# Batches of 424 nodes instead of 400, split row stores and a deeper table stage in a graph network kernel

**Trace summary.** One profiled execution on the slowest core, in us unless ns is written; L12 is line 12 of the kernel. 1 busy time (PEld: TensorE's weight loads), 2 busy tenths in 40 slices (PEclk: granted clock), 3 DMA queues, 4 the chain that ended last, 5 costly groups with the idle time before them and its releaser, 6 DMA issues.

```text
span 3365.2 us, 74835 instructions
## 1 busy us (share of the span) xinstructions
PE 3062.3 (91%) x20161; PEld 2577.8 (77%) x20161; DVE 2405.2 (71%) x6311; ACT 1795.0 (53%) x3665; POOL 2014.8 (60%) x2013
## 2 busy tenths in 40 slices
PE   5665799999999999799999998999999899999998
PEld 4554577777777777688888887888888788888886
DVE  7000698888888888566666665666666589999998
ACT  1111477777777777344444443444444356666666
POOL 0000776555555540477777776777777677777775
PEclk6555799999999999899999999999999999999999
DMA  5554566655656554588878776777887778887776
GB/s 162 172 171 151 158 181 180 192 164 174 189 153 194 170 168 131 164 224 225 225 222 225 222 217 189 224 222 224 226 222 225 195 202 225 222 216 216 217 214 174
DMA packets 643913, 660.03 MB, mean 196 GB/s; under 512 B 65318, under 2 KB 543335, under 8 KB 643645
## 3 DMA queue, kind: packets, MB, share of 16 engines
q1 hardware_dynamic: 579034, 526.45, 52.1%
q0 software_dynamic: 64736, 132.11, 17.5%
HBM read 426.61 MB, written 231.68 MB: 196 GB/s over the span
## 4 chain that ended last, share of the span: by engine, by line
POOL 42%; PE 19%; issue 18%; SPq 9%; DMA 6%; DVE 4%; ACT 1%; POOLq 1%; DVEq 0%; ACTq 0%
POOL rows_b L1385 41%; SPq L453 6%; PE bank L995 3%; DMA resid_rows<-fres_b 3%; PE bank L1001 2%; PE bank L1005 2%; PE bank L1011 2%; PE bank L986 2%; PE bank L1026 2%; PE bank L975 2%; PE bank L980 2%; PE bank L976 2%; SPq L457 1%; PE bank L1022 1%; POOL frows_b L957 1%
## 5 line engine op out<-in xcount | busy, mean ns | idle before, releaser
L1385 POOL DMA_INDIRECT rows_b<-y_table,idx_b x1500 | 1468.0, 979 | 618.9 <-issue 448.1
L957 POOL DMA_INDIRECT frows_b<-hs_table,fidx_b x500 | 539.4, 1079 | 669.8 <-DVE fidx_b L1097 293.9
L1591 DVE TENSOR_TENSOR pre_b<-bank,rows_b 128x512 f32<-128x512 f32 x375 | 257.7, 687 | 331.2 <-issue 237.4
L1488 PE MATMUL bank<-z_b,to_slot 128*128 128x128 f32 x3000 | 411.9, 281 | 57.5 <-DVE pre_b L1591 56.5
L1480 PE MATMUL bank<-psi_dst_s,xt_b 128*128 128x128 f32 x3000 | 404.7, 279 | 32.7 <-DMA xt_b<-xT 15.3
L1488 PEld LDWEIGHTS bank<-z_b,to_slot 128*128 128x128 f32 x3000 | 367.2, 193 | 75.8 <-issue 65.1
L1585 DVE TENSOR_SCALAR to_node<-iota_row,dloc_c,invdeg_c 128x128 f32<-128x128 f32 x1500 | 422.6, 366 | 0.0
L1541 ACT COPY agg_b<-bank 128x400 f32<-128x400 f32 x375 | 181.8, 485 | 420.6 <-PE bank L1496 420.6
L1496 PE MATMUL bank<-to_node,m_b 128*128 128x128 f32 x3000 | 397.7, 276 | 3.4 <-ACT m_b L1549 3.4
L1480 PEld LDWEIGHTS bank<-psi_dst_s,xt_b 128*128 128x128 f32 x3000 | 371.9, 195 | 35.0 <-issue 29.2
L1549 ACT ACTIVATE m_b<-pre_b 128x512 f32<-128x512 f32 x375 | 235.2, 627 | 299.4 <-DVE pre_b L1591 297.8
(11 more groups left out here) (158 smaller groups left out, 5213.6 us busy)
## 6 DMA issues: line engine op xcount, KB each, us to landing
dl_b<-dloc_d SPq DMA_DIRECT2D x375, 256.0 KB
xt_b<-xT SPq DMA_DIRECT2D x375, 200.0 KB
xT<-xnew_b SPq DMA_DIRECT2D x250, 200.0 KB
y_table<-yrow_b SPq DMA_DIRECT2D x250, 200.0 KB
fdl_b<-dloc_d SPq DMA_DIRECT2D x125, 256.0 KB, 5.2
xt_in<-in_xT SPq DMA_DIRECT2D x100, 250.0 KB, 6.3
hs_table<-hs_out SPq DMA_DIRECT2D x100, 250.0 KB
fx_b<-in_xT SPq DMA_DIRECT2D x125, 200.0 KB, 5.8
```

The lines of the kernel that those rows point to most:

```text
L957: nc.gpsimd.indirect_dma_start(frows_b[:, i.slot(AHEAD), k, :], None, hs_table, bass.IndirectOffsetOnAxis(ap=fidx_b[:, i.slot(AHEAD), k:k ...
L1385: nc.gpsimd.indirect_dma_start(rows_b[:, i.slot(UNROLL), k, :], None, table, bass.IndirectOffsetOnAxis(ap=idx_b[:, i.slot(UNROLL), k:k + 1 ...
L1488: last = nc.tensor.matmul(wide[1][:, b * D:(b + 1) * D], to_slot[:, j.slot(2), b * SLOTS:(b + 1) * SLOTS], z_b[:, j.slot(2), b * D:(b + 1) ...
L1591: v.tensor_tensor(pre_b[:, j.slot(2), :], wide[1][:, 0:K * D], rows_b[:, j.slot(UNROLL), :, :].rearrange("p k d -> p (k d)"), ALU.add).the ...
```

**Starting point.**

| | us |
|---|---|
| median of 3 runs | 3380.68 |
| lowest, highest | 3373.27, 3386.21 |
| profiled execution, time | 3367.01 |
| profiled execution, span | 3365.2 |
| TensorE matmul busy | 3062.3 (91%) |
| TensorE weight load busy | 2577.8 (77%) |
| VectorE busy | 2405.2 (71%) |
| ScalarE busy | 1795.0 (53%) |
| GpSimd busy | 2014.8 (60%) |

**Task.**

```python
def attention(x, src, dst):                      # L0
    h_src, h_dst = x @ W_src, x @ W_dst          # [50000, 8, 16]
    e = leaky_relu(h_src[src] + h_dst[dst], 0.2)
    s = einsum('ehd,hd->eh', e, attn)
    p = exp(s - segment_max(s, dst)[dst])
    alpha = p / (segment_sum(p, dst)[dst] + 1e-8)
    out = segment_sum(h_src[src] * alpha, dst) @ W_out + b_out + x
    return layernorm(out) * gamma + beta

def layers(x, src, dst):                         # L1, 3 layers
    for l in range(3):
        m = relu(concat([x[dst], x[src]]) @ psi_w[l] + psi_b[l])
        agg = segment_sum(m, dst) / max(degree, 1)
        x = relu(concat([x, agg]) @ phi_w[l] + phi_b[l]) + x
    return x @ dp_w + dp_b

x = layernorm(x + attention(x, src, dst))
x = layernorm(x + layers(x, src, dst))
```

**Modification.** The batch grows to 424 nodes, so that 118 batches cover 50,032 padded nodes; the start nodes of the four windows change with it. Row stores and loads, which now have 106 partitions, are split into one transfer of 96 partitions and one of 10, and the stores of the edge tables into 112 and 6. The table stage works on 98 tiles of 512 nodes, with six buffers instead of three, three banks of PSUM instead of two, and ScalarE instead of SyncE issuing the stores. In the attention stage the masks of a group of four batches are loaded four batches later in SyncE's program, and the two row stores count on one semaphore. Some stages run their last turn of the loop unrolled. Left out below are renamings in the general path.

```diff
-BN = 400
-BATCHES = N // BN
+BN = 424
+BATCHES = -(-N // BN)
 NBLK = BATCHES * K
 WIN = 128
-FROM = (0, 88, 184, 272)
+FROM = (0, 92, 204, 296)
 CT = 4
 CP = BN // CT
+PARTS = ((0, 96), (96, CP))
 BS = K * SLOTS
 UNROLL = 6
 AHEAD = 16
 Q = 4
 GROUPS = -(-BATCHES // Q)
 LANES = Q * K * H
-TP, TT = 125, 4
+TP, TT = 128, 4
 TN = TP * TT
-TILES = N // TN
+TILES = -(-N // TN)
+NP = TILES * TN
+assert NP >= BATCHES * BN
+TB = 6
 LAYERS = 3
 EPS = 1e-5
 BIG = 1e30
 GP = BATCHES
+TABLE_PARTS = ((0, 112), (112, GP))
 GG = K
-EC = E // TP
+EP = 125
+EC = E // EP
...
+def walk(eng, body, count, lag, reach=2, pause=None, meanwhile=None, unroll=UNROLL, short=0):
 
 
 
     first = -(-(lag + reach) // unroll)
     for off in range(first * unroll):
         body(At(0, off, count, unroll))
-    turns = count // unroll
+    turns = count // unroll - short
     for start, end in ((first, turns),) if pause is None else ((first, pause), (pause, turns)):
         if start == pause:
             meanwhile()
         with eng.Fori(start, end) as turn:
             for off in range(unroll):
                 body(At(turn, off, count, unroll))
-    for off in range(count % unroll + lag):
+    for off in range(count - turns * unroll + lag):
         body(At(0, turns * unroll + off, count, unroll))
...
-        hs_table = dram("hs_table", [N, D])
-        attT = dram("attT", [D, N])
-        resid_rows = dram("resid_rows", [N, D])
-        xT_l = [dram(f"xT_{l}", [D, N]) for l in range(LAYERS)]
-        y_table = [dram(f"y_table_{l}", [N, D]) for l in range(LAYERS)]
+        hs_table = dram("hs_table", [NP, D])
+        attT = dram("attT", [D, NP])
+        resid_rows = dram("resid_rows", [NP, D])
+        xT_l = [dram(f"xT_{l}", [D, NP]) for l in range(LAYERS)]
+        y_table = [dram(f"y_table_{l}", [NP, D]) for l in range(LAYERS)]
...
+            for lo, hi in TABLE_PARTS:
+                sp.dma_start(masks_d.rearrange("(p g) m s -> p (g m s)", g=GG)[lo:hi, :],
+                             masks[lo:hi, :, :, :].rearrange("p g m s -> p (g m s)")).then_inc(tables_out, 16)
+                sp.dma_start(dloc_d.rearrange("(p g) s -> p (g s)", g=GG)[lo:hi, :],
+                             dloc_r[lo:hi, :, :].rearrange("p g s -> p (g s)")).then_inc(tables_out, 16)
+            sp.wait_ge(tables_out, 16 * 2 * len(TABLE_PARTS))
...
-        xt_in = sb("xt_in", [D, 3, TN])
-        hs_out = sb("hs_out", [TP, 3, TT, D])
-        t_in = [sem(f"t_in{s}") for s in range(3)]
-        t_out = [sem(f"t_out{s}") for s in range(3)]
+        xt_in = sb("xt_in", [D, TB, TN])
+        hs_out = sb("hs_out", [TP, TB, TT, D])
+        t_in = [sem(f"t_in{s}") for s in range(TB)]
+        t_out = [sem(f"t_out{s}") for s in range(TB)]
         t_mm = sem("t_mm")
         t_ev = sem("t_ev")
 
         def rows_of(table, i):
             return table[bass.ds(i.n(0, TN), TN), :].rearrange("(t p) d -> p t d", p=TP)
+
+        table_p = (bank[0], bank[1], bank[5])
 
         def table_sync(sp):
             def body(i):
                 if i.live():
-                    wait(sp, t_mm, i.n(-2))
-                    sp.dma_start(xt_in[:, i.slot(3), :], xT[:, bass.ds(i.n(0, TN), TN)]).then_inc(t_in[i.slot(3)], 16)
-                k = i.back(3)
-                if k.live():
-                    sp.wait_ge(t_ev, k.n(1))
-                    sp.dma_start(rows_of(hs_table, k), hs_out[:, k.slot(3), :, :]).then_inc(t_out[k.slot(3)], 16)
-            walk(sp, body, TILES, 3)
-            for s in range(3):
-                sp.wait_ge(t_out[s], 16 * len(range(s, TILES, 3)))
+                    wait(sp, t_mm, i.n(1 - TB))
+                    sp.dma_start(xt_in[:, i.slot(TB), :], xT[:, bass.ds(i.n(0, TN), TN)]).then_inc(t_in[i.slot(TB)], 16)
+            walk(sp, body, TILES, 0, reach=TB)
+            for s in range(TB):
+                sp.wait_ge(t_out[s], 16 * len(range(s, TILES, TB)))
 
         def table_tensor(pe):
             pe.wait_ge(const_in, ALL_CONSTS)
 
             def body(i):
                 if i.live():
-                    pe.wait_ge(t_in[i.slot(3)], i.use(3, 1) * 16)
-                    wait(pe, t_ev, i.n(-1))
+                    pe.wait_ge(t_in[i.slot(TB)], i.use(TB, 1) * 16)
+                    wait(pe, t_ev, i.n(-2))
                     for t in range(TT):
-                        last = nc.tensor.matmul(bank[i.slot(2)][0:TP, t * D:(t + 1) * D],
-                                                xt_in[:, i.slot(3), t * TP:(t + 1) * TP], w_src_s[:], start=True, stop=True)
+                        last = nc.tensor.matmul(table_p[i.slot(3)][0:TP, t * D:(t + 1) * D],
+                                                xt_in[:, i.slot(TB), t * TP:(t + 1) * TP], w_src_s[:], start=True, stop=True)
                     last.then_inc(t_mm, 1)
 
             walk(pe, body, TILES, 0, pause=3, meanwhile=lambda: prep_tensor(pe))
@@ -477,10 +484,14 @@
             def body(i):
                 if i.live():
                     act.wait_ge(t_mm, i.n(1))
-                    wait(act, t_out[i.slot(3)], i.use(3) * 16)
-                    nc.scalar.copy(hs_out[:, i.slot(3), :, :].rearrange("p t d -> p (t d)"),
-                                   bank[i.slot(2)][0:TP, :]).then_inc(t_ev, 1)
-            walk(act, body, TILES, 0)
+                    wait(act, t_out[i.slot(TB)], i.use(TB) * 16)
+                    nc.scalar.copy(hs_out[:, i.slot(TB), :, :].rearrange("p t d -> p (t d)"),
+                                   table_p[i.slot(3)][0:TP, :]).then_inc(t_ev, 1)
+                k = i.back(1)
+                if k.live():
+                    act.wait_ge(t_ev, k.n(1))
+                    act.dma_start(rows_of(hs_table, k), hs_out[:, k.slot(TB), :, :]).then_inc(t_out[k.slot(TB)], 16)
+            walk(act, body, TILES, 1)
...
-                if i.opens(Q):
-                    s = i.slot(2 * Q) // Q
-                    held = min(Q, BATCHES - i.n()) * K if i.fixed else Q * K
-                    wait(sp, q_seg_sum, i.use(Q, -1))
+                late = i.back(4)
+                if late.opens(Q):
+                    s = late.slot(2 * Q) // Q
+                    held = min(Q, BATCHES - late.n()) * K if late.fixed else Q * K
+                    wait(sp, q_seg_sum, late.use(Q, -1))
                     sp.dma_start(fmask_b[0:held * H, s, :, :].rearrange("p m s -> p (m s)"),
-                                 masks_d[bass.ds(i.n(0, K), held), :, :].rearrange("k m s -> k (m s)").unsqueeze(1)
+                                 masks_d[bass.ds(late.n(0, K), held), :, :].rearrange("k m s -> k (m s)").unsqueeze(1)
                                  .broadcast_to([held, H, 4 * SLOTS])).then_inc(h_mask_in[s], 16)
                 b, d = i.back(15), i.back(17)
                 if b.live():
@@ -938,13 +949,15 @@
                     sp.dma_start(xT_l[0][:, bass.ds(b.n(0, BN), BN)], x1T_b[:, b.slot(4), :]).then_inc(h_x1_out[b.slot(4)], 16)
                 if d.live():
                     sp.wait_ge(h_yev, d.n(1))
-                    sp.dma_start(node_rows(y_table[0], d), fy_b[:, d.slot(4), :, :]).then_inc(h_y_out[d.slot(4)], 16)
+                    for lo, hi in PARTS:
+                        sp.dma_start(node_rows(y_table[0], d)[lo:hi, :, :], fy_b[lo:hi, d.slot(4), :, :]).then_inc(h_rows_out[d.slot(4)], 16)
                     sp.wait_ge(h_res, d.n(1))
-                    sp.dma_start(node_rows(resid_rows, d), fres_b[:, d.slot(4), :, :]).then_inc(h_res_out[d.slot(4)], 16)
+                    for lo, hi in PARTS:
+                        sp.dma_start(node_rows(resid_rows, d)[lo:hi, :, :], fres_b[lo:hi, d.slot(4), :, :]).then_inc(h_rows_out[d.slot(4)], 16)
             walk(sp, body, BATCHES, 17, reach=4, unroll=AHEAD)
             for s in range(4):
-                for o in (h_x1_out, h_y_out, h_res_out):
-                    sp.wait_ge(o[s], 16 * len(range(s, BATCHES, 4)))
+                for o, stores in ((h_x1_out, 1), (h_rows_out, 2 * len(PARTS))):
+                    sp.wait_ge(o[s], 16 * stores * len(range(s, BATCHES, 4)))
...
-                    wait(act, h_y_out[d.slot(4)], d.use(4) * 16)
+                    wait(act, h_rows_out[d.slot(4)], d.use(4) * 32 * len(PARTS))
...
-                    wait(dve, h_res_out[d.slot(4)], d.use(4) * 16)
+                    wait(dve, h_rows_out[d.slot(4)], d.use(4) * 32 * len(PARTS))
...
-            walk(dve, body, BATCHES, 13, reach=4, unroll=AHEAD)
+            walk(dve, body, BATCHES, 13, reach=4, unroll=AHEAD, short=1)
...
-                    sp.dma_start(x1_b[:, j.slot(3), :, :], block_rows(resid_rows, j)).then_inc(g_x1[j.slot(3)], 16)
+                    for lo, hi in PARTS:
+                        sp.dma_start(x1_b[lo:hi, j.slot(3), :, :], block_rows(resid_rows, j)[lo:hi, :, :]).then_inc(g_x1[j.slot(3)], 16)
                 k = i.back(lag)
                 if k.live():
                     if not last_layer:
                         sp.wait_ge(g_xnew, k.n(base + 1))
```

(111 more changed lines are left out.)

1 line of the change is left out of this document (removed).

**After the run.** The kernel now needs 10.1% less time.

| | us |
|---|---|
| before, median | 3383.44 (3373.27 to 3390.25) |
| after, median | 3043.43 (3026.92 to 3055.65) |
| ratio after to before | 0.8994, 95% interval 0.8937 to 0.9051 |
| profiled execution after, time and span | 3033.48, 3031.7 |

The windows of the profile after come first (us, busy time and instructions of PE, PEld, DVE, ACT and POOL, granted clock, DMA share, GB/s): the table stage, attention, a layer.

The account below looks back on a forecast made before the run. The kernel was taken as a chain of stages, each with its own limit; savings of 78 us (table), 56 (attention) and 92 (layers) sum to 226, giving 3155 us, stated as 3165 with contention, range 3105 to 3245 us.

Parts of the forecast that it names:

- The cause of the table stage's pace: Table stage: 3.03 us a tile because load and store share one queue and stores must land before three buffers are reused.
- The limit that was to follow: Table stage after the change: TensorE's 2.1 us or traffic at 224 GB/s, about 2.3 us a tile, 78 us less.
- Attention: Attention stage: later masks and even row stores return 0.2 us a batch; 118 batches of 8.0 us replace 125, 56 us less.
- The even row stores: Attention stage: with the later mask load, they should return half of TensorE's idle time, 0.2 us a batch.
- The layers: Three layers: gathers do not grow with the batch; 7 batches fewer each save 106 us, wider matmuls take 14, 92 us less.
- The general path: Whole run: if a fuller batch misses its four blocks of 128 edges, five passes make over 11,600 us; slower given 0.04.
- The 10 us kept back for contention: Whole kernel: a little added for contention to the summed 3155 us, giving the forecast of 3165 us.

**Why the prediction was wrong: the limit of the table stage.**

The forecast was 3165 us and the kernel took 3043. The largest part of the gain is in the table stage, which went from 339 to 175 us (164 of the 333 us between the two profiled executions; attention gave 80, the layers 89), and there the main cause is how the row store is cut into partitions, not the deeper pipeline. With tiles of 125 partitions put back alone the changed kernel took 3199.5 us and its table stage 337 us; with the six buffers, three banks and second queue taken out alone, and 128 partitions kept, it took 3071.9 us and the stage 212 us. With tiles of 125 partitions whose stores were cut into 112 and 13 it took 3035.5 us and the stage 184 us.

**The cause of the table stage's pace failed.** The prediction said that a tile took 3.03 us because load and store shared a queue and a store had to land before one of three buffers was reused, and that depth would cure it. The wait on the store was real: in the kernel before, the copies of the table stage wait 236 us for stores.

```profile
L481 ACT COPY hs_out<-bank 125x512 f32<-125x512 f32 x100 | 58.5, 585 | 257.0 <-DMA hs_table<-hs_out 236.3 <-PE bank L470 20.7
```

But a wait for a landing is a matter of latency or of throughput, and the row does not say which. It was throughput: with twice the buffers and a second queue and still 125 partitions, a tile took 2.96 us, and issuing a store held ScalarE for 2.57 us. The kernel before had a sign of it: SyncE waited for no semaphore between 50 and 300 us and yet was held some 2.1 us by issuing each load, behind a store on the same queue. With the store of 125 cut into 112 and 13, a tile took 1.45 us. The counts of copies in the 80 us from 80 to 160 us put it together, depth standing for the six buffers, three banks and second queue: 27 tiles before, 27 with depth alone, 45 with 128 partitions alone, 55 with depth and the cut, 58 with depth and 128 partitions.

The Trainium skill (DMA: Bandwidth & Descriptors, Why a DMA increments its semaphore by 16 and not by 1, on how many engines) states that a transfer goes over the largest number of engines up to 16 that divides the slowest dimension of both its sides. Worked out by it, that is 5 for 125 partitions and 16 for 128 and 112. The tile times of the five kernels agree, and so does the mean busy share of the 16 engines, 0.56 with 125 partitions and depth, while ScalarE was held at each store, and 1.11 after. No view here shows the engines one by one, so this reason for what the cut does is not shown. An estimate by that page: the five engines would each carry 51,200 bytes of a tile's store and 16,000 of its load, and at the 374 GB/s of the kernel after, 23.4 GB/s an engine, that is 2.87 us, beside the 2.96 us measured.

**The limit that was to follow failed too.** The prediction let the new stage end at TensorE's 2.1 us for a tile at half clock or at the 224 GB/s that the layers moved, 2.3 us a tile. Measured were 1.38 us (58 copies in 80 us) and 374 GB/s. Transfers are still what the copies wait for (between 80 and 160 us):

```profile
L488 ACT COPY hs_out<-bank 128x512 f32<-128x512 f32 x58 | 34.0, 586 | 46.9 <-DMA hs_table<-hs_out 46.9
```

So traffic was the right kind of limit, at the wrong rate. Both figures were read from stages that something else held back. The granted clock was 0.50 (the lower of the two levels, 1.2 GHz) while a tile came every 2.96 to 3.03 us; it was 0.97 with a tile every 1.78 us and 1.00 (2.4 GHz) with one every 1.38 us, where a matmul record takes 294 ns instead of 434. The layers' 224 GB/s came at a DMA share of 0.80, with GpSimd's gathers back to back; the table stage after shows a share of 1.11. The term was 78 us and measured 164.

**Attention: the right wait, a term of half its size.** The prediction had SyncE stalling in front of the masks once in four batches, row stores late behind it and TensorE waiting, and gave back half of TensorE's idle time, 0.2 us a batch; wider matmuls were to take as much again, which left 56 us for the seven batches fewer. The stage lost 80 us (1045 to 965). SyncE's waits in the kernel before (total us, times, longest, between 500 and 1300 us) show the stall,

```profile
SPq L932 <- DVE seg_sum L1141: 358.1, 25, 19.0
```

and TensorE's wait for ScalarE's copy after the change (between 300 and 1050 us) that it is gone, where before it was 17.7 us in 23 times:

```profile
PE bank L999 <- ACT fy_b L1057: 1.6, 4, 0.5
```

Nearly all of the idle time came back: TensorE is busy 694.66 of 700 us. A batch of 400 went from 8.0 to 7.58 us (66 batches in 500 us, row stores split), 0.42 us less and not 0.2; wider matmuls cost about what was said, 64 batches of 424 in 500 us being 7.81 us each. With the masks put back alone, attention took 26 us more; at batches of 400 with whole row stores, but late masks, it took 998 us, 47 less than before. What makes up the other 21 us no run separates, but a second wait of TensorE, behind VectorE's residual rows, is a candidate of that size. It is in the kernel before (500 to 1300 us) and nearly absent with the masks put back early and the split stores kept (300 to 1050 us):

```profile
PE bank L995 <- DVE fres_b L1118: 16.8, 19, 2.2
```

```profile
PE bank L1008 <- DVE fres_b L1131: 3.0, 3, 1.4
```

The even row stores that the prediction counted in were worth at most 6 us of attention, for stores of 100 partitions and with the masks late; with the masks early they, or the semaphore that the two stores now share, may be worth more.

**The layers: right, for all that the runs can tell.** Four gathers do not grow with the batch, and 21 batches fewer at 5.06 us, less a little for wider matmuls, were to give 92 us; the layers lost 89 us (653, 652, 676 to 617, 618, 657), though the third layer varies by as much as it lost. With batches of 400 put back alone they took 652, 656 and 704 us. A batch went from 5.06 to 5.11 us (235 gathers in 300 us), where 5.10 was forecast. In the first layer after the change (1250 to 1650 us) GpSimd waited for nothing but its own issue (total us, times, longest):

```profile
POOL rows_b L1398 <- issue: 96.0, 315, 0.3
```

TensorE is 98% busy beside it in both kernels, and most of its work for a batch does not grow with the batch either; no run says which of the two would set the pace alone.

**The rest.** The general path, forecast as the way to end slower, was not taken. The 10 us kept back for contention were not needed. Of the 122 us by which the time lay under the forecast, the table stage accounts for 86, attention for 24.

**What to carry to other kernels.**

When an engine waits for a transfer, ask whether the transfer is late or slow: if the rate stays put when buffers are added, look at how the transfer is cut. In this case the cuts that worked had 112 and 128 partitions, both multiples of 16, by splitting off the rest or by padding the work. It paid only where transfers were the limit: cutting stores of 125 partitions gave 153 us in the table stage, cutting stores of 100 nothing that could be told from the variation in the batches. And a limit read in a starved stage, be it a clock or a bandwidth, was not the limit of that stage once it was fed.

**What the runs showed of the hardware.**

With a deep pipeline, a store of 125 partitions and 250 KB held the ScalarE that issued it for 2.57 us where one of 128 partitions held it for 0.38 us, so a slow cut of a store can take away compute time on ScalarE as well as bandwidth. The hold need not fall on the store itself: with three buffers and one queue, issuing the store of 125 partitions took SyncE 0.30 us and the load behind it 2.1 us, and with 128 partitions that load took 0.34 us. And the granted clock was 0.97 in a window in which TensorE was busy 67% (tiles of 128 partitions, shallow pipeline, 1.78 us a tile), and 0.50 in windows with 69% (125 partitions, 2.96 us a tile). The share was nearly the same at either level, and a matmul's records were longer at the lower one (425 ns against 307 in the page's means of the two runs), so the share alone did not tell the levels apart.
